# A fused attention and expert kernel: engine orders rewritten, key and query banks read together, the first expert block moved into the attention tail

## The chip, the cores and the metric

One core of one Trainium2 chip runs the program. The metric is device time in microseconds (us) of one execution. Three runs of the kernel before gave 836.26, 837.38 and 838.11 us; the median, 837.38 us, is the time before.

## What is computed

`x` has 4 sequences of 2048 tokens with 256 channels. The result is `x + attention(xn) + experts(xn)`, where `xn` is the layer norm of `x`:

```python
q = elu(xn @ Wq.T + bq) + 1;  k = elu(xn @ Wk.T + bk) + 1;  v = xn @ Wv.T + bv   # 16 heads of 16
kv = einsum('bthd,bthe->bhde', k, v)
out = einsum('bthd,bhde->bthe', q, kv) / clip(einsum('bthd,bhd->bth', q, k.sum(1)), 1e-6)
attention = out @ Wo.T + bo
combine = top-2 weights of softmax(xn @ Wg) over 8 experts, made to sum to 1
experts = sum over e of combine[:, e] * (relu(xn @ W1[e]) @ W2[e])
```

Each fp32 product is made in three passes of split parts (high by high, high by low, low by high).

## The kernel before, in words

**Main loop.** The 8192 tokens are 64 tiles of 128, in 16 groups of four. Each engine has its own program, a hand-written loop `for at in range(SLOTS)` over 97 slots; in slot `at` each engine does its share of tile `at` and of older work that has come due. Within a slot the order of an engine's statements is the order of its queue. Tables `STEADY` and `LAST` (L285-286) say how many slots after its group's start each step of the attention output comes: WEIGH (`q` by the key sums, DVE), SCALE (divide, DVE), TURN (transpose, PE), LEAD (high part, ACT), REST (low part, DVE), PROJECT (two pairs of tiles, PE), ADD (residual, two pairs, DVE). `STEADY` is 7, 8, 10, 11, 12, 13, 14 slots after slot `16 + 4g`; groups 11 to 15 use these numbers from a longer list, `LAST`, since the loop of tiles ends at slot 64. `SLOTS` runs on to 97: that is the tail.

**One tile.** PE makes keys and router logits into one PSUM bank (`ps_k`, L1147) and queries into the next (`ps_q`, L1150), six matmuls each. ACT takes `relu(-z)` and `relu(z)` of the key bank (L601, L603), copies the logits (L615), then does the same two relus of the query bank (L609, L610), and one exponential over both (L620). DVE adds (L774). PE may start the next tile's keys when the key bank has been read, and its queries when the query bank has. Two slots later PE adds keys by `xn` into `ps_g` (`sums`, L1162).

**Waits between the engines around this.** PE's `turn(n+1)` (L1132, first slot of a group) transposes the next group's `xn` into the bank `ps_t`, which queries use too, so it waits for DVE's REST of the same slot (L919). `turn_queries` (L1210) waits for DVE's `rest_of_xn` (L761) for the same reason. `output_projection(g, 1)` needs the bank `ps_o`, so it waits for DVE's ADD of pair 0 (L927) in the same slot. In DVE's loop (L1012-1063) these three stand behind `key_query`, the router's steps (`top_half`, `pick`, `weights`, `slots`) and `copy_sums`. In ACT's loop (L664-690) LEAD and `leading_xn` stand behind the tile's relus and exponential.

**Output projection.** For each tile the output bias goes into PSUM by a matmul with 2 rows (`ones_two` by `bo_both`, L1228), followed by six matmuls of 256 columns (L1121); two tiles are a pair, and 32 pairs are made.

**Router and POOL.** Each unit of 8 tiles gets slots in the experts' lists; POOL scatters its rows to DRAM with 16 indirect DMAs (L536; 28 for unit 5), between `inverse_deviation` for later groups. ACT's `normalize` (L588) overwrites a ring buffer of `xn`, so from group 6 on it waits until the scatters of the unit three before have landed.

**Experts.** 71 blocks of 256 rows: load w1 and rows (SP), split into parts (ACT L704, L699; DVE L1092, L1081), transpose (PE L1285), first layer `ps_h`, second layer `ps_y` of the block before, scale (ACT L715), scatter-add to the output (POOL L569). SP loads the first two blocks at slot 93 (L418); ACT, DVE and PE start on block 0 behind their loops, PE after it has waited for all of the attention (L1272-1275), since the expert stage reuses all eight PSUM banks: `ps_t, ps_kq, ps_g, ps_o, ps_m` take banks 0-1, 2-3, 4-5, 6, 7, and `ps_x, ps_h, ps_y` take 0-1, 2-5 (block parity 0 in 2-3) and 6-7.

## Time and profile before

| what | value |
|---|---|
| median of 3 runs | 837.38 us |
| the profiled execution, its own time | 835.38 us |
| its span, first to last instruction | 833.7 us |
| PE, DVE, ACT, POOL busy | 746.8, 516.3, 446.6, 425.0 us |
| mean granted TensorE clock | 0.945 of 2.4 GHz |
| chain that ended last, by engine | PE 76%, ACT 7%, DVE 7%, issue 5%, DMA 2%, POOL 2% |

In rows of a timeline the columns are start and duration in us, engine, line, operation, output and inputs with their shapes, count, and in brackets the idle time before with what ended it. A matmul's end is modelled: the next one often starts before it. "issue" is a wait that the profile shows no releaser for. PEld is the weight load, which overlaps PE.

### The profile page before, as it was taken

Reading aid. Unit: us, or ns where it says so; the run is one execution under the profiler, and the core shown is the slowest. Engines: PE = TensorE matmul, PEld = TensorE weight load, DVE = VectorE, ACT = ScalarE, POOL = GpSimd, SP = SyncE. Lnnn points to the kernel's source line nnn. Section 1 sums busy time; section 2 is a strip of 40 time slices with the busy share of each in tenths; the row PEclk is TensorE's granted clock in tenths of the full one; section 3 lists DMA queues with packets and bytes.
Section 4 is the critical chain, followed back from the end, with each engine's and each line's share of the span. In section 5 each row is a group of like instructions: output and inputs, shape, how many; then the busy total and the mean of one; then the engine's idle time right before and its main releaser. Section 6 shows DMA issues by size and latency. Waiting matters only on the chain.

```text
span 833.7 us, 19312 instructions
## 1 busy us (share of the span) xinstructions
PE 746.8 (90%) x5580; PEld 708.5 (85%) x5581; DVE 516.3 (62%) x1273; ACT 446.6 (54%) x1048; POOL 425.0 (51%) x388
## 2 busy tenths in 40 slices
PE   5897796978877985897999999999999999999992
PEld 4787786877777874777999999999999999999992
DVE  5675977767667568765556555565555656556550
ACT  5997865455554421114555555655556555565550
POOL 5257773627277547000555546555464554645544
PEclk9999989899989987698999999999999999999996
DMA  6245553424334324256777777777777677777753
GB/s 189 79 133 150 162 172 110 163 76 134 124 130 156 110 94 159 77 187 194 168 183 162 187 168 165 181 162 182 174 169 182 159 185 164 173 185 157 185 93 39
DMA packets 74578, 125.53 MB, mean 151 GB/s; under 512 B 8994, under 2 KB 32548, under 8 KB 74532
## 3 DMA queue, kind: packets, MB, share of 16 engines
q1 hardware_dynamic: 46132, 85.69, 32.6%
q0 software_dynamic: 27168, 37.70, 24.2%
q10 hardware_dynamic: 1232, 1.57, 0.6%
q8 instruction: 23, 0.38, 0.2%
q14 instruction: 23, 0.19, 0.1%
HBM read 78.86 MB, written 46.07 MB: 150 GB/s over the span
## 4 chain that ended last, share of the span: by engine, by line
PE 76%; ACT 7%; DVE 7%; issue 5%; DMA 2%; POOL 2%; SPq 0%; POOLq 0%; ACTq 0%; DVEq 0%
PE ps_h L1121 24%; PE ps_y L1121 24%; PE ps_o L1121 6%; PE ps_kq L1121 6%; PE ps_g L1162 4%; PE ps_x L1285 4%; PE ps_t L1210 2%; PE ps_t L1132 2%; PE ps_o L1228 2%; ACT xa L588 1%; DVE qs L919 1%; ACT kqf L609 1%; ACT kqf L601 1%; POOL rows_by_expert L536 1%; ACT kqf L620 1%
## 5 line engine op out<-in xcount | busy, mean ns | idle before, releaser
L569 POOL DMA_INDIRECT out<-ys,token_u x142 | 234.2, 1650 | 264.1 <-issue 99.8
L1121 PE MATMUL ps_y<-w2s,hts 128*128 x1704 | 220.9, 286 | 0.0
L1121 PE MATMUL ps_h<-xgs,w1b 128*128 128x256 f32 x1704 | 214.1, 282 | 2.8 <-DVE xgs L1081 2.8
L1121 PEld LDWEIGHTS ps_h<-xgs,w1b 128*128 128x128 f32 x1704 | 207.5, 190 | 3.4 <-DVE xgs L1081 3.4
L1121 PEld LDWEIGHTS ps_y<-w2s,hts 128*128 128x128 f32 x1704 | 208.2, 191 | 0.0
L536 POOL DMA_INDIRECT rows_by_expert<-xa,slot_u x124 | 132.0, 1064 | 89.1 <-DVE slot_u L857 44.4
L1092 DVE TENSOR_TENSOR w1b<-w1raw,w1b 128x512 fp32r<-128x512 f32 x142 | 97.5, 687 | 126.7 <-ACT w1b L704 126.7
L715 ACT ACTIVATE ys<-ps_y,factor 128x256 f32<-128x256 f32 x142 | 59.6, 471 | 131.4 <-PE ps_y L1121 131.4
L1121 PE MATMUL ps_kq<-wkq,xns 128*128 128x264 f32 (+1 forms) x768 | 117.0, 303 | 7.1 <-ACT logits L615 3.7
L1121 PEld LDWEIGHTS ps_kq<-wkq,xns 128*128 128x128 f32 x768 | 104.0, 195 | 13.6 <-issue 5.5
L1086 DVE SCALAR_TENSOR_TENSOR hts<-ps_h,hts 128x512 fp32r<-128x512 f32 x142 | 97.0, 683 | 5.1 <-ACT hts L709 5.1
L704 ACT CAST w1b<-w1raw 128x512 fp32r<-128x512 f32 x142 | 87.1, 614 | 13.3 <-DMA w1raw<-in_L_ffn_W 13.3
L709 ACT ACTIVATE hts<-ps_h 128x512 fp32r<-128x512 f32 x142 | 85.6, 602 | 5.6 <-PE ps_h L1121 4.1
L601 ACT ACTIVATE kqf<-ps_kq 128x256 f32<-128x256 f32 x64 | 25.2, 394 | 97.0 <-PE ps_kq L1121 97.0
L1162 PE MATMUL ps_g<-xa,kqf 128*128 128x257 f32 x256 | 72.8, 410 | 2.8 <-DVE gs L865 2.8
L774 DVE TENSOR_TENSOR kqf<-kqf,positive 128x512 f32<-128x512 f32 x64 | 43.9, 685 | 46.4 <-ACT kqf L620 46.4
L1081 DVE TENSOR_TENSOR xgs<-ps_x,xgs 128x512 fp32r<-128x512 f32 x71 | 49.1, 692 | 37.8 <-ACT xgs L699 37.8
L699 ACT CAST xgs<-ps_x 128x512 fp32r<-128x512 f32 x71 | 41.7, 587 | 53.1 <-PE ps_x L1285 53.1
L1162 PEld LDWEIGHTS ps_g<-xa,kqf 128*128 128x128 f32 x256 | 48.7, 210 | 7.7 <-issue 3.0
L1121 PE MATMUL ps_o<-ms,qs 128*128 128x256 f32 x276 | 51.8, 330 | 0.0
L1121 PEld LDWEIGHTS ps_o<-ms,qs 128*128 128x128 f32 x276 | 41.2, 218 | 6.8 <-issue 2.2
L1285 PE MATMUL ps_x<-ident,xg 128*128 128x128 f32 x284 | 42.7, 273 | 3.3 <-DMA xg<-rows_by_expert 3.3
(155 smaller groups left out, 787.1 us busy)
## 6 DMA issues: line engine op xcount, KB each, us to landing
w1raw<-in_L_ffn_W SPq DMA_DIRECT2D x71, 512.0 KB
xg<-rows_by_expert SPq DMA_DIRECT2D x71, 266.0 KB, 3.3
xr<-in_L_attn_x SPq DMA_DIRECT2D x32, 256.0 KB, 3.6
out<-xr SPq DMA_DIRECT2D x32, 256.0 KB, 2.5
xt<-in_L_attn_x SPq DMA_DIRECT2D x15, 512.0 KB
wraw<-in_L_ffn_W SPq DMA_DIRECT2D x14, 256.0 KB, 3.0
out<-ys,token_u POOLq DMA_INDIRECT x142, 4.4
rows_by_expert<-xa,slot_u POOLq DMA_INDIRECT x124, 2.9
```

What stands on the lines that cost most here:

```text
L536: pool.indirect_dma_start(pairs_dram, bass.IndirectOffsetOnAxis(ap=index, axis=0), xa[:, (2 * w + t // TILES) % XRING, t % TILES, :], None ...
L569: pool.indirect_dma_start(out_tokens, bass.IndirectOffsetOnAxis(ap=token_u[:, k, s:s + 1], axis=0), ys[:, k, s], None, compute_op=ALU.add) ...
L704: nc.scalar.copy(w1b[:, k % 2, u, :, HI], w1raw[:, k % 2, :, u * BLOCK:(u + 1) * BLOCK]).then_inc(w1_hi, 1)
L709: nc.scalar.activation(hts[:, k % 2, HI, 2 * u:2 * u + 2], ps_h[:, k % 2, u], ACT.Relu).then_inc(h_hi, 1)
L715: nc.scalar.activation(ys[:, k, s], ps_y[:, k % 2, s], ACT.Copy, scale=factor[:, k, s:s + 1]).then_inc(y_scaled, 1)
L774: nc.vector.tensor_tensor(key_and_query(i), key_and_query(i), positive[:, i % 2], ALU.add).then_inc(kq_ready, 1)
L1081: nc.vector.tensor_tensor(xgs[:, k % 2, LO], ps_x[:, k % 2], xgs[:, k % 2, HI].bitcast(F32), ALU.subtract).then_inc(xg_split, 1)
L1086: nc.vector.scalar_tensor_tensor(out=hts[:, k % 2, LO, 2 * u:2 * u + 2], in0=ps_h[:, k % 2, u], scalar=0.0, in1=hts[:, k % 2, HI, 2 * u:2 ...
L1092: nc.vector.tensor_tensor(w1b[:, k % 2, u, :, LO], w1raw[:, k % 2, :, u * BLOCK:(u + 1) * BLOCK], w1b[:, k % 2, u, :, HI].bitcast(F32), AL ...
L1121: ins = nc.tensor.matmul(out, stationary(s_), moving(m_), start=first and i == 0, stop=last and i == len(PASSES) - 1)
L1162: ins = nc.tensor.matmul(ps_g[:, h, 0:C + 1], key_row(i)[:, h * P:(h + 1) * P], xa[:, n % XRING, t, 0:C + 1], start=u == 0, stop=u == NT - 1)
L1285: ins = nc.tensor.transpose(ps_x[:, k % 2, h, s * P:(s + 1) * P], xg[:, k % 2, s, h * P:(h + 1) * P], ident[:, :])
```

## The change

Eight edits: (1) ACT reads key and query bank with one pair of relus, after both are made, and PE starts the next tile only after both relus and the logits copy; (2) the orders of ACT's and DVE's slots are rewritten; (3) DVE's tail is a loop of its own, with `tables()` at slot 65 instead of 68 and `rest_of_m(3)` at slot 75 instead of 72; (4) PE's `sums` go first in slots 64 and 65; (5) the bias is one matmul of 128 rows by 512 columns for both tiles of a pair (its other 126 rows are zero); (6) `ps_g` and `ps_kq` swap banks, so that `ps_h` of block 0 lies on `ps_g`, and block 0's transposes move to slot 90, with its splits in slots 89 and 91 of DVE; (7) SP loads the first two blocks at slot 82 instead of 93; (8) PE's and ACT's wait for the end of the attention moves behind, or into, block 0.

```diff
-        ps_t, ps_kq, ps_g, ps_o, ps_m = psums(
+        ps_t, ps_g, ps_kq, ps_o, ps_m = psums(
...
+        LAST_GROUP = NT + TILES * (GROUPS - 1)
+        FIRST_LOADS, FIRST_TURN = LAST_GROUP + LAST[WEIGH], LAST_GROUP + LAST[REST] + 1
@@ sync
-                if at == LAST_LOAD + 1:
+                if at == FIRST_LOADS:
                     a_ended(sp)
                     sp.wait_ge(table_ready, 4)
                     step(0, range(2))
@@ gpsimd
+            pool.memset(bo_both[:, :].bitcast(F32), 0.0).then_inc(consts_ready, 1)
...
-            pool.memset(ones_two[:, :].bitcast(F32), 1.0).then_inc(route_consts, 1)
+            pool.memset(ones_all[:, :].bitcast(F32), 1.0).then_inc(route_consts, 1)
@@ scalar
+            def signed_parts(i):
+                act.wait_ge(z_ready, i + 1)
                 wait(act, kx_used, i - KRING + 1)
...
+                nc.scalar.activation(key_and_query(i), ps_kq[:, :, 0:C], ACT.Relu, scale=-1.0).then_inc(negative_ready, 1)
+                wait(act, kq_ready, i - 1)
+                nc.scalar.activation(positive[:, i % 2], ps_kq[:, :, 0:C], ACT.Relu).then_inc(positive_ready, 1)
...
-                if at < TT:
-                    key_parts(at)
-                    copy_logits(at)
-                    query_parts_of(at)
-                    exponential(at)
                 if s is not None and v == 2:
                     copy_sums(s)
...
+                if w is not None and u == (1 if w < UNITS - 1 else 0):
+                    gate_exp(w)
                 g = attention(at, LEAD)
                 if g is not None:
                     leading_q(g)
                 if at < TT:
                     if t == 1 and n + 1 < GROUPS:
                         leading_xn(n + 1)
+                    signed_parts(at)
+                    copy_logits(at)
+                    exponential(at)
...
-            attention_ended(act)
...
+                    if first:
+                        act.wait_ge(o_ready, 2 * GROUPS)
                     leading_h(b, k, 0)
@@ vector
+                if at == FIRST_TURN - 1:
+                    for u in range(FU):
+                        rest_of_w1(0, 0, u)
+                if at == FIRST_TURN + 1:
+                    rest_of_xg(0, 0)
@@ tensor
             def keys_and_queries(i):
-                wait(pe, kneg_ready, i)
-                wait(pe, kpos_ready, i)
-                wait(pe, logits_copied, i)
-                project(i, ps_k[:, 0:KG], slice(0, KG)).then_inc(zk_ready, 1)
                 wait(pe, negative_ready, i)
                 wait(pe, positive_ready, i)
+                wait(pe, logits_copied, i)
+                project(i, ps_k[:, 0:KG], slice(0, KG))
                 project(i, ps_q[:, 0:C], slice(KG, KG + C)).then_inc(z_ready, 1)
...
+                nc.tensor.matmul(bank, ones_all[:, :], bo_both[:, :].unsqueeze(1).to_broadcast([P, 2, C]), start=True, stop=False)
                 for a_ in range(2):
-                    nc.tensor.matmul(bank[:, a_], ones_two[:, :], bo_both[:, :], start=True, stop=False)
...
+                if at >= TT and at - LAG < TT:
+                    sums(at - LAG)
+                if at == FIRST_TURN:
+                    turn_gathered(0, 0, 0)
...
-            attention_ended(pe)
-            pe.wait_ge(logits_copied, TT)
-            pe.wait_ge(kq_ready, TT)
+            pe.wait_ge(g_copied, 2 * B)
...
                     first_layer(b, k, p, 0)
                     first_layer(b, k, p, 1)
+                    if not earlier:
+                        attention_ended(pe)
+                        pe.wait_ge(logits_copied, TT)
+                        pe.wait_ge(kq_ready, TT)
                     if not (last and k == count - 1):
                         turn_gathered(b + 1, (k + 1) % STEP, p + (k + 1) // STEP)
```

DVE's new order within a slot below 64 is: REST, ADD pair 0, ADD pair 1, `key_query(at-1)`, `copy_sums` (v 2), `mask_kv` (v 6), `rest_of_xn` (t 2), `rest_of_m` (v 8), `top_half` and `pick` (u 0), `weights` (u 1), `slots` (u 2), `tile_stats` and `tile_moments` (t 2), `rest_of_ffn`, the other `top_half`, WEIGH, SCALE; v, u and t are the slot within 16, 8 and 4. From slot 64 on it is: `key_query`, `top_half`, `pick`, `weights` (slot 64), `slots` (65), `mask_kv` (70), REST, `copy_sums` (66), ADD pair 0, SCALE, ADD pair 1, `tables()` (65), `rest_of_m` (75), WEIGH, then the splits of block 0 (89 and 91).

## Rows read from the trace of the kernel before

**Rows 1.** Busy time by stage; columns: stretch, length, engines, granted clock, DMA share, GB/s.

```profile
17.00:69.00 52.00, 47.75 (x340) 43.31 (x339) 35.64 (x142) 48.61 (x145) 23.15 (x30) 1.00 0.39 122
69.00:110.00 41.00, 31.57 (x200) 29.00 (x199) 34.05 (x111) 27.40 (x79) 32.78 (x38) 0.89 0.47 147
110.00:286.00 176.00, 148.59 (x941) 133.26 (x940) 121.36 (x354) 92.81 (x266) 97.99 (x111) 0.91 0.39 129
...
303.00:374.00 71.00, 56.64 (x281) 45.20 (x281) 54.12 (x118) 9.30 (x19) 17.63 (x16) 0.78 0.37 122
374.00:390.00 16.00, 10.17 (x63) 9.56 (x64) 8.29 (x16) 6.19 (x12) 0.00 (x0) 0.79 0.69 225
390.00:815.00 425.00, 425.00 (x3609) 425.00 (x3608) 243.05 (x483) 242.74 (x482) 226.31 (x137) 1.00 0.73 168
```

**Rows 2.** Who waited for whom: total us, times, longest.

```profile
PE ps_t L1132 <- DVE qs L919: 17.4, 8, 4.2
...
PE ps_o L1228 <- DVE xr L927: 11.6, 5, 3.9
```

**Rows 3.** Timeline, two such waits, at 219 us and at 145 us.

```profile
219.00 1.28 DVE L919 TENSOR_TENSOR qs<-ps_t,qs 128x512 fp32r<-128x512 f32 x2
...
220.38 1.94 PE L1132 MATMUL ps_t<-ident,xa 128*128 128x128 f32 x8 [2.83 <-DVE qs L919]
...
145.68 0.55 PE L1228 MATMUL ps_o<-bo_both,ones_two 2*128 2x256 f32 x1 [3.87 <-DVE xr L927]
```

**Rows 4.** Timeline, bias matmuls and products of one pair at full clock.

```profile
296.14 0.38 PE L1228 MATMUL ps_o<-bo_both,ones_two 2*128 2x256 f32 x1
...
296.45 0.97 PE L1121 MATMUL ps_o<-ms,qs 128*128 128x256 f32 x6
...
297.36 0.38 PE L1228 MATMUL ps_o<-bo_both,ones_two 2*128 2x256 f32 x1
```

**Rows 5.** Timeline, one tile's projection and its reading; the next projection's start.

```profile
30.70 1.79 PE L1121 MATMUL ps_kq<-wkq,xns 128*128 128x264 f32 x12
...
31.83 0.39 ACT L601 ACTIVATE kqf<-ps_kq 128x256 f32<-128x256 f32 x1 [0.66 <-PE ps_kq L1121]
...
32.54 0.38 ACT L609 ACTIVATE kqf<-ps_kq 128x256 f32<-128x256 f32 x1
...
33.60 1.09 ACT L596 ACTIVATE xns<-ps_t 128x512 fp32r<-128x512 f32 x2
...
78.93 0.16 ACT L615 COPY logits<-ps_kq 128x8 f32<-128x8 f32 x1
...
79.29 1.68 PE L1121 MATMUL ps_kq<-wkq,xns 128*128 128x264 f32 x12 [1.25 <-ACT logits L615]
```

**Rows 6.** Timeline, first and last of unit 0's 16 scatters; ACT behind them.

```profile
49.30 1.24 POOL L536 DMA_INDIRECT rows_by_expert<-xa,slot_u  x1 [8.73 <-ACT xa L588]
...
74.67 1.08 POOL L536 DMA_INDIRECT rows_by_expert<-xa,slot_u  x1 [0.16 <-issue]
...
77.41 1.09 ACT L588 ACTIVATE xa<-xt,shift,rstd 128x256 f32<-128x256 f32 x2 [5.45 <-issue]
```

**Rows 7.** Timeline, the tail and the start of the experts.

```profile
329.43 1.97 PE L1210 MATMUL ps_t<-ident,kqf 128*128 128x128 f32 x8 [6.99 <-DVE kqf L912]
...
337.51 0.69 DVE L886 TENSOR_TENSOR ms<-ps_m,ms 128x512 fp32r<-128x512 f32 x1 [4.32 <-ACT ms L641]
...
372.80 0.97 PE L1121 MATMUL ps_kq<-ms,qs_last 128*128 128x256 f32 x6
...
377.03 0.89 PE L1285 MATMUL ps_x<-ident,xg 128*128 128x128 f32 x4 [3.26 <-DMA xg<-rows_by_expert]
...
379.32 5.23 PE L1121 MATMUL ps_h<-xgs,w1b 128*128 128x256 f32 x24 [1.40 <-DVE xgs L1081]
...
389.67 3.11 PE L1121 MATMUL ps_y<-w2s,hts 128*128 x24
```

**Rows 8.** DMA of the residual tile: us from issue to landing, minimum, median, maximum.

```profile
DMA to landing us min/median/max: 2.0/3.3/7.7
```

More of the change, by code:

```diff
@@ L681, in _ @@
                     leading_q(g)
-                if w is not None and u == (1 if w < UNITS - 1 else 0):
-                    gate_exp(w)
                 if at < TT:
@@ L1016, in _ @@
                 last_unit = w == UNITS - 1
-                if 0 <= at - 1 < TT:
-                    key_query(at - 1)
+                if at >= TT:
+                    continue
+                g = attention(at, REST)
+                if g is not None:
+                    rest_of_q(g)
+                g = attention(at, ADD)
+                if g is not None:
+                    add_attention(g, 0)
+                g = attention(at, ADD, 1)
+                if g is not None:
+                    add_attention(g, 1)
+                if at > 0:
+                    key_query(at - 1)
+                if s is not None and v == 2:
+                    copy_sums(s)
+                if s is not None and v == 6:
+                    mask_kv(s)
+                if t == 2 and n + 1 < GROUPS:
+                    rest_of_xn(n + 1)
+                if s is not None and v == 8:
+                    rest_of_m(s)
                 if w is not None and u == 0:
@@ L1021, in _, with rest_of_xg, rest_of_w1 @@
                     pick(w)
-                if s is not None and v == 8:
-                    rest_of_m(s)
-                if w is not None and u == (0 if last_unit else 1):
+                if w is not None and u == 1:
                     weights(w)
-                if w is not None and u == (1 if last_unit else 2):
+                if w is not None and u == 2:
                     slots(w)
-                if s is not None and v == 2:
-                    copy_sums(s)
+                if t == 2 and n + 3 < GROUPS:
+                    tile_stats(n + 3, range(TILES))
+                    tile_moments(n + 3)
+                if at % 2 == 1 and at // 2 < CHUNKS:
+                    rest_of_ffn(at // 2)
+                if at % UT == 5:
+                    top_half(at // UT, 0)
+                g = attention(at, WEIGH)
+                if g is not None:
+                    weigh(g)
+                g = attention(at, SCALE)
+                if g is not None:
+                    invert(g)
+                    scale(g)
+            def rest_of_xg(b, k):
+                dve.wait_ge(xg_hi, b + 1)
+                nc.vector.tensor_tensor(xgs[:, k % 2, LO], ps_x[:, k % 2], xgs[:, k % 2, HI].bitcast(F32), ALU.subtract
+                                        ).then_inc(xg_split, 1)
+            def rest_of_w1(b, k, u):
+                dve.wait_ge(w1_hi, FU * b + u + 1)
+                nc.vector.tensor_tensor(w1b[:, k % 2, u, :, LO], w1raw[:, k % 2, :, u * BLOCK:(u + 1) * BLOCK],
+                                        w1b[:, k % 2, u, :, HI].bitcast(F32), ALU.subtract).then_inc(w1_split, 1)
+            for at in range(TT, SLOTS):
+                s, v = sequence_end(at)
+                last, past = UNITS - 1, at - TT
+                if past == 0:
+                    key_query(TT - 1)
+                    top_half(last, 1)
+                    pick(last)
+                    weights(last)
+                if past == 1:
+                    slots(last)
+                if v == 6 and s == B - 1:
+                    mask_kv(s)
                 g = attention(at, REST)
@@ L1032, in _ @@
                     rest_of_q(g)
-                if at < TT and t == 2 and n + 1 < GROUPS:
-                    rest_of_xn(n + 1)
+                if past == 2:
+                    copy_sums(B - 1)
                 g = attention(at, ADD)
@@ L1037, in _ @@
                     add_attention(g, 0)
-                g = attention(at, SCALE) if at >= TT else None
+                g = attention(at, SCALE)
                 if g is not None:
@@ L1044, in _ @@
                     add_attention(g, 1)
-                if s is not None and v == 6:
-                    mask_kv(s)
-                if at < TT:
-                    if t == 2 and n + 3 < GROUPS:
-                        tile_stats(n + 3, range(TILES))
-                        tile_moments(n + 3)
-                    if at % 2 == 1 and at // 2 < CHUNKS:
-                        rest_of_ffn(at // 2)
-                if at < TT and at % UT == 5:
-                    top_half(at // UT, 0)
+                if past == 1:
+                    tables()
+                if v == 11 and s == B - 1:
+                    rest_of_m(s)
                 g = attention(at, WEIGH)
@@ L1057, in _ @@
                     weigh(g)
-                g = attention(at, SCALE) if at < TT else None
-                if g is not None:
-                    invert(g)
-                    scale(g)
-                if at == TT + 4:
-                    tables()
+                if at == FIRST_TURN - 1:
[3 more added lines that the diff above has]
+                    rest_of_xg(0, 0)
             dve.wait_ge(table_ready, 4)
```

66 lines of the change are left out of this document (21 added, 45 removed).

## The prediction

> **What bounds the kernel now.** I read the windows by stage first [rows 1]. From 390 to 815 us PE is busy for 425.0 of 425 us at clock 1.00: the expert stage is bound by PE, and no edit takes an instruction out of it, so it is only moved. What can be won lies before 390. There are four stretches. From 17 to 69 us (slots 0 to 18) ACT is busy for 48.6 of 52 us, at 2.9 us a tile. From 69 to 110 (to slot 27) PE is idle for 9.4 us at clock 0.89. From 110 to 286 (32 slots, 5.5 us each) PE is busy for 148.6 of 176 us at clock 0.91, while DVE is busy for only 121.4 and ACT for 92.8: no engine is full, so engines wait for each other in turn. From 303 to 374, the tail, PE has 56.6 of 71 us at clock 0.78.
>
> The list of waits says who these are [rows 2]: PE waits 17.4 us at its `xn` transposes for DVE's low part of the queries, and 11.6 us at the bias matmul for DVE's ADD. The timeline shows both [rows 3]. In each DVE is busy with other queued work, not with what PE wants: the REST at 219.00 stood behind `key_query` and the router's steps, and PE waited 2.83 us; the ADD stood behind `slots` and `copy_sums`, and PE waited 3.87 us. After gaps like these PE runs at its lower level (1.2 GHz), which is the 0.91 of [rows 1]. So the middle stretch is lost to queue order, and the price of a wait is paid twice.
>
> **Middle stretch, order of DVE and ACT: about -29 us.** PE's 148.6 busy us contain slow work. A mean clock of 0.91 over 176 us means 15.8 us of clock missing; part of it falls on idle time, so I take 12 us of it as longer work: 136.6 us at full clock. To this come three things.
> - Bias. Today each pair has two bias steps; from the start of one to the first product is 296.45 - 296.14 = 0.31 us, while six products take 297.36 - 296.45 = 0.91, or 0.152 us for 256 columns [rows 4]. One matmul of 512 columns by 128 rows is not in the trace. Bounds: 0.15 (as one product) and 0.62 (as today). I take 0.30, twice a product, since it streams twice a product's columns and is as full as they are. That is 0.62 - 0.30 = 0.32 us a pair, 16 pairs: -5 (bounds 0 and -7.5).
> - Joint relus. Before, PE could overwrite the key bank while the query bank was read. Now project, read, project is a chain. ACT starts on the key bank 31.83 - 30.70 = 1.13 us after the projection starts; the query half adds about 0.85: 1.98. The two relus become 512 columns wide; a pair of that width takes 1.09 us together with its tail, 0.5 each in succession (line 596): 1.0 [rows 5]. From the start of the logits copy to PE's next projection 79.29 - 78.93 = 0.36. Sum 3.33 us a tile. What hides it is PE's other work: the projection's 12 matmuls at 0.152 are 1.8, the four of `sums` 0.6, eight transposes 0.9 (half of the 1.94 us at the lower level in [rows 3]), a pair 2 x (0.31 + 0.91) - 0.32 = 2.1. So the first slot of a group (1.8 + 0.9 + 0.6 = 3.3) just covers it, the second and third (with a pair each) do, and the fourth (2.4) leaves 0.9. That is 8 groups by 0.9: +7. ACT's own load hardly changes: two relus of 256 columns with the logits copy take 32.54 - 31.83 = 0.71, so four are about 1.1, against 1.0.
> - Waits that stay. REST and ADD are now DVE's first work in their slots, LEAD and `leading_xn` stand before the relus in ACT's: each is ready before PE has finished the slot's projection. But DVE's work is uneven: 121.4 us over 32 slots are 3.8 a slot, REST alone is 1.28, and all of the router's steps fall into a few of each eight slots, one of them PE's shortest but one (3.3); DVE catches up over the next. I allow 1 us a group: +8.
>
> 136.6 - 5 + 7 + 8 = 147 us in place of 176. DVE with 121.4 and ACT with 92.8 us of work fit. The term lies between -12 (waits only halve) and -36 (no wait left).
>
> The Trainium skill (Perfetto Trace Analysis, "Optimizing Tensor Performance") asks that matmul groups rotate through PSUM banks so that one is emptied while the next is computed. By it the joint reading is a step back, as the 3.33 us chain says; it is what the slower rival below is made of.
>
> **First 27 slots: +3 us.** Here PE has no pairs to hide the chain, so a tile takes 3.33 instead of 2.9, over 18 slots +7.5 us. But today ACT then stands idle for 5.45 us until unit 0's scatters have landed [rows 6]: 16 scatters run from 49.30 to 74.67, and ACT goes on at 77.41. They start when slot 10 is reached, 10 x 0.42 = 4 us later than now, so this wait takes in over half of the delay, and unit 1's scatters, which POOL does without a pause behind unit 0's, take in some more at slot 26. Left: +3. If POOL absorbs all it is 0; if nothing, 27 x 0.42 = +11. In the last five slots, 286 to 303, one uncovered slot of the kind above adds +1.
>
> **Tail: -4.3 - 1.3 us.** PE waits 6.99 us for a SCALE that stands behind `tables()` [rows 7]. `tables()` only moves from slot 68 to 65, and ADD and `copy_sums` wait for it instead: 0. DVE waits 4.32 us for the last sequence's matrix at 337.51 with REST and SCALE of later groups queued behind: moved to slot 75 that idle time goes, and the tail from there is DVE's chain: -4.3 (bounds 0 and -6). The last four pairs, which PE makes in one piece, save 4 x 0.32 = 1.3. The early sums cost nothing: PE waits there for the router anyway.
>
> **Start of the experts: -7 us.** PE's last product ends at 372.80 + 0.97 = 373.77; it waits 3.26 us for rows, then 1.40 for the split, runs the first layer slowly (5.23 us), and starts the second layer at 389.67: 15.9 us later [rows 7]. With the first transposes, splits and loads hidden in the tail the path is transposes 0.6, first layer 3.1 (as the second layer's row, 24 matmuls at full clock), transposes 0.6, a wait for block 1's split of 1.4 as now, first layer 3.1: 8.8. Gain 7 (bounds 3 and 9). Cover for the splits is PE's last four pairs, some 8 us; DVE's three operations there, 2.1 us, stand in gaps. SP issues 1.5 MB of loads (two times 512 and 266 KB) eleven slots earlier, ahead of the residual tiles that need 3.3 us, at worst 7.7, to land [rows 8]; with a ring of three an ADD can be late: +1 (0 to +4).
>
> **Sum.** -29 + 3 + 1 - 4.3 - 1.3 - 7 + 1 = -36.6 us. The profiled execution took 835.38 us (span 833.7, 1.7 around it), 2.0 less than the median, 837.38; nothing in the terms scales with that, so I set the change against the median: 837.4 - 36.6 = 800.8, forecast **800 us**.
>
> **Rivals.**
> - *DVE's order only moves the waits.* REST first delays `key_query`, so `sums` and SCALE come late, and the router's long slots leave PE idle as before, half the waits stay. For it: DVE has 83% of the forecast's 147 us, and each PE gap over some 3 us also costs clock. Against: DVE idles a third of that stretch now. The middle term becomes -14: 816 us. Chance 0.19.
> - *Bias and early block don't do what they say.* The merged matmul costs as much as the two, and the loads hold up the residual tiles by what the early block gains: -36.6 + 5 + 1.3 + 7 = -23.3, 814 us. Chance 0.10. The first half of this is also a rule: in the Trainium skill (TensorE: Matmul & The Clock Gate, "Back-to-back issue gap") the time goes by columns, about 109 ns for 256 and 216 for 512, so that merging alone gives nothing. The 0.31 us against 0.152 of [rows 4] speaks against it.
> - *Slower: the chain of projection and reading isn't hidden.* At every tile PE waits from the end of the projection to the logits copy, 3.33 - 1.8 = 1.5 us, if `sums` and pairs are not ready when it stands there, since DVE or the `gate_exp` that now stands ahead of ACT's relus is late. In the middle stretch that is 32 x 1.5 = 48 us in place of 7: -36.6 + 41 = +4, 842 us. It decides from 1.4 us a tile on ((36.6 + 7) / 32). Against: pairs and transposes depend on work slots older. Chance 0.04.
> - My forecast has 0.67.
>
> **Range and chances.** The terms' bounds added give 785 to 830; both milder rivals lie inside. I give 786 to 821. Faster by over 0.2% (1.7 us, about what a measurement of this kernel can tell) 0.95, within 0.2% 0.01, slower 0.04.
>
> **What would show it.** Right: in the waits PE's L1132 and bias rows nearly gone; the eight middle groups at 18 to 19 us each instead of 22; clock near 0.98 there; relu pairs of some 0.6 us per instruction; tiles in the first stretch 3.3 us apart, an idle ACT before `normalize` at slot 18 of under 3 us; first layer of block 0 right behind the last pair and at full clock. Wrong: a new PE wait for the relus in more than one slot of four, ACT waiting at `gate_exp`, DVE waiting for residual tiles, or an idle PE of over 3 us anywhere between slots 27 and 60.

## The result and the profile after

The changed kernel takes 783.66 us (median of 4 runs, 781.13 to 784.32); the kernel before takes 836.82 us on the same chip. The ratio is 0.9357, 95% interval 0.9333 to 0.9382: 53 us faster. The forecast was 800 us with a range of 786 to 821: the direction was right, the gain of 37 us was too small, and the range missed by 2.3 us.

The profiled execution has a span of 782.2 us (before 833.7). The windows by stage of the kernel after, with the columns of [rows 1]:

```profile
17.00:75.00 58.00, 51.45 (x350) 45.48 (x350) 39.56 (x153) 47.66 (x112) 25.89 (x35) 1.00 0.38 115
75.00:112.00 37.00, 29.46 (x199) 26.73 (x200) 28.89 (x102) 26.47 (x61) 26.87 (x34) 0.95 0.44 143
112.00:244.00 132.00, 125.08 (x939) 117.56 (x938) 122.99 (x359) 89.77 (x206) 95.11 (x104) 1.00 0.52 166
...
258.00:330.00 72.00, 44.60 (x295) 40.11 (x295) 56.56 (x121) 11.89 (x23) 29.02 (x27) 0.86 0.50 166
330.00:345.00 15.00, 12.20 (x80) 12.20 (x81) 8.62 (x19) 6.03 (x12) 1.10 (x1) 0.77 0.58 174
345.00:760.00 415.00, 415.00 (x3525) 415.00 (x3524) 237.90 (x474) 236.88 (x473) 224.58 (x136) 1.00 0.74 170
```

The third row is the middle stretch; it is cut 2.7 us wider than the 32 slots, which take 129.3 us (table below) in place of 176 [rows 1], at granted clock 1.00 in place of 0.91. Note DVE in this row: 123 of 132 us, 93%. It is nearly a second bound there now. PE is at 95%. Of the two waits of [rows 2] the one for ADD is gone from this stretch, and the one for REST, at the `xn` transposes, fell from 17.4 us to 4.2; the rest of PE's idle time is a wait for the reading of the two banks. From the list of waits:

```profile
PE ps_t L1155 <- issue: 4.2, 4, 1.2
PE ps_kq L1144 <- ACT logits L608: 2.6, 5, 0.6
```

The list names no releaser for the first, but the timeline does: the transposes start 0.1 us after DVE's REST has ended.

```profile
114.78 1.28 DVE L910 TENSOR_TENSOR qs<-ps_t,qs 128x512 fp32r<-128x512 f32 x2
...
116.16 1.06 PE L1155 MATMUL ps_t<-ident,xa 128*128 128x128 f32 x8 [1.20 <-issue]
```

The same events mark the stages in each kernel: the starts of ACT's exponential of slots 27, 59 and so on (one a slot, line 612 after), and the start of the first `ps_y` matmul (second layer, block 0). This table is worked out from the timelines; the last row is the sum up to there.

```
us                        before   after   change   forecast
start of slot 0             18.9    20.4     +1.5   }
slots 0 to 18               51.6    55.5     +3.9   } +3
slots 18 to 27              41.3    37.0     -4.3   }
slots 27 to 59             175.7   129.3    -46.4   -29
slots 59 to 63              14.9    14.8     -0.1   +1
slot 63 to first ps_y       87.3    81.7     -5.6   -11.6
first ps_y                 389.7   338.8    -50.9   -36.6
```

(Counted by ACT's first relus instead of exponentials the middle is 176.2 and 129.3, -46.8.) So the miss lies in the middle stretch, which gained 17 us more than forecast, while the end gained 6 us less. Behind the first `ps_y` nothing changed (444.0 and 443.4 us).

Three readings of the timeline after. First, a tile in the first stretch:

```profile
35.12 0.60 ACT L601 ACTIVATE kqf<-ps_kq 128x512 f32<-128x512 f32 x1
35.62 0.59 ACT L603 ACTIVATE positive<-ps_kq 128x512 f32<-128x512 f32 x1
36.10 0.17 ACT L608 COPY logits<-ps_kq 128x8 f32<-128x8 f32 x1
...
38.12 0.60 ACT L601 ACTIVATE kqf<-ps_kq 128x512 f32<-128x512 f32 x1 [1.32 <-PE ps_kq L1144]
```

The chain that the forecast put at 3.33 us a tile takes 3.0 here (35.12 to 38.12), with ACT idle for 1.32 of it. Over the first 18 slots a tile takes 55.5 / 18 = 3.1 us, and ACT waits for PE at 11 of them, 10.3 us in all. Second, a pair, to be held against [rows 4]:

```profile
184.00 0.40 PE L1248 MATMUL ps_o<-bo_both,ones_all 128*128 128x512 f32 x1
184.24 1.58 PE L1144 MATMUL ps_o<-ms,qs 128*128 128x256 f32 x12
185.66 0.38 PE L1183 MATMUL ps_g<-xa,kqf 128*128 128x257 f32 x1
```

The bias takes 0.24 us and the twelve products 1.42, which is 0.118 each, not 0.152: the products became faster too, though nothing in them was changed. The timeline of the kernel before, in windows so narrow that it merges no neighbours that differ, says which ones:

```profile
295.94 0.28 PE L1121 MATMUL ps_kq<-wkq,xns 128*128 128x256 f32 x1
296.14 0.38 PE L1228 MATMUL ps_o<-bo_both,ones_two 2*128 2x256 f32 x1
296.45 0.38 PE L1121 MATMUL ps_o<-ms,qs 128*128 128x256 f32 x1
296.67 0.40 PE L1121 MATMUL ps_o<-ms,qs 128*128 128x256 f32 x2
```

From start to start: the matmul ahead of the bias step (the last of a projection) takes 0.20 us, the bias step 0.31, the first product behind it 0.22, and each one further away 0.12. So 0.152 is the mean of four products at 0.12 and two at 0.21 to 0.22. Third, the tail, where PE's idle times of 9.5, 5.2 and 3.2 us stand, with SP's queue:

```profile
274.83 0.77 PE L1248 MATMUL ps_o<-bo_both,ones_all 128*128 128x512 f32 x1 [9.51 <-DVE xr L918]
...
304.78 0.41 SPq L397 DMA_DIRECT2D w1raw<-in_L_ffn_W  x1
...
308.23 0.34 SPq L404 DMA_DIRECT2D xg<-rows_by_expert  x1
308.62 0.91 SPq L393 DMA_DIRECT2D out<-xr  x2
314.57 0.96 SPq L388 DMA_DIRECT2D xr<-in_L_attn_x  x2
...
318.05 0.69 DVE L918 TENSOR_TENSOR xr<-ps_kq,xr 128x512 f32<-128x512 f32 x1 [6.53 <-DMA xr<-in_L_attn_x]
318.88 0.77 PE L1248 MATMUL ps_kq<-bo_both,ones_all 128*128 128x512 f32 x1 [5.16 <-DVE xr L918]
...
325.73 2.98 PE L1144 MATMUL ps_h<-xgs,w1b 128*128 128x256 f32 x24
328.24 0.69 DVE L918 TENSOR_TENSOR xr<-ps_kq,xr 128x512 f32<-128x512 f32 x1 [3.20 <-DMA xr<-in_L_attn_x]
332.80 5.49 PE L1144 MATMUL ps_h<-xgs,w1b 128*128 128x256 f32 x24 [3.16 <-DVE xgs L1053]
```

SP issues the experts' first four loads from 304.78 to 308.6. The store of a residual tile that was ready at 304.8 is issued behind them, at 308.62; that store frees the ring slot for the load at 314.57, and DVE, then PE, wait for it. The wait in the queue is only a part of this. The second of the two stores, issued at 309.09, needed 6.1 us to land (over the whole trace the median is 3.1):

```profile
DMA to landing us min/median/max: 6.1/6.1/6.1
```

Block 0's first layer runs right behind the last pair (325.73), at full clock. Block 1's split waits for an ADD whose residual tile is late (328.24), PE waits 3.16 us for the split, and this first layer then takes 5.49 us instead of 2.98.

### The profile page after: what moved, and what is told of

Read it like the earlier page. It is cut to its first block, busy times and chain, and to the rows that moved or that the text cites. A ratio compares the mean times of both kernels' runs of the same rounds, so it can differ in the third digit from the quotient of the medians.

```text
span 782.2 us, 18988 instructions
## 1 busy us (share of the span) xinstructions
PE 704.7 (90%) x5548; PEld 680.8 (87%) x5549; DVE 513.2 (66%) x1273; ACT 436.9 (56%) x920; POOL 430.7 (55%) x389
## 4 chain that ended last, share of the span: by engine, by line
PE 77%; DVE 7%; issue 5%; DMA 4%; ACT 4%; POOL 1%; SPq 1%; POOLq 0%; DVEq 0%; ACTq 0%
PE ps_y L1144 26%; PE ps_h L1144 26%; PE ps_kq L1144 10%; PE ps_g L1183 4%; PE ps_x L1266 4%; PE ps_o L1144 4%; PE ps_t L1155 2%; DMA out<-xr 1%; PE ps_t L1231 1%; ACT kqf L601 1%; DMA xt<-in_L_attn_x 1%; DMA out<-ys,token_u 1%; POOL rows_by_expert L534 1%; DMA xr<-in_L_attn_x 1%; PE ps_o L1248 1%
## 5 line engine op out<-in xcount | busy, mean ns | idle before, releaser
L1058 DVE TENSOR_TENSOR w1b<-w1raw,w1b 128x512 fp32r<-128x512 f32 x142 | 97.5, 687 | 123.6 <-ACT w1b L694 123.6
L534 POOL DMA_INDIRECT rows_by_expert<-xa,slot_u x124 | 137.4, 1108 | 59.4 <-issue 32.8
L1144 PE MATMUL ps_kq<-wkq,xns 128*128 128x264 f32 (+1 forms) x768 | 113.7, 298 | 17.8 <-ACT logits L608 13.4
L1144 PEld LDWEIGHTS ps_kq<-wkq,xns 128*128 128x128 f32 x768 | 101.3, 192 | 29.3 <-issue 14.1
L601 ACT ACTIVATE kqf<-ps_kq 128x512 f32<-128x512 f32 x64 | 38.3, 598 | 61.5 <-PE ps_kq L1144 61.4
L1183 PE MATMUL ps_g<-xa,kqf 128*128 128x257 f32 x256 | 67.6, 388 | 0.0
L1183 PEld LDWEIGHTS ps_g<-xa,kqf 128*128 128x128 f32 x256 | 44.7, 193 | 3.9 <-issue 0.2
L612 ACT ACTIVATE kqf<-kqf 128x512 f32<-128x512 f32 x64 | 42.0, 656 | 0.0
L586 ACT ACTIVATE xa<-xt,shift,rstd 128x256 f32<-128x256 f32 x64 | 35.0, 609 | 6.5 <-POOL shift L468 3.6
```

Of the source, the lines that this page charges most:

```text
L534: pool.indirect_dma_start(pairs_dram, bass.IndirectOffsetOnAxis(ap=index, axis=0), xa[:, (2 * w + t // TILES) % XRING, t % TILES, :], None ...
L601: nc.scalar.activation(key_and_query(i), ps_kq[:, :, 0:C], ACT.Relu, scale=-1.0).then_inc(negative_ready, 1)
L1058: nc.vector.tensor_tensor(w1b[:, k % 2, u, :, LO], w1raw[:, k % 2, :, u * BLOCK:(u + 1) * BLOCK], w1b[:, k % 2, u, :, HI].bitcast(F32), AL ...
L1144: ins = nc.tensor.matmul(out, stationary(s_), moving(m_), start=first and i == 0, stop=last and i == len(PASSES) - 1)
L1183: ins = nc.tensor.matmul(ps_g[:, h, 0:C + 1], key_row(i)[:, h * P:(h + 1) * P], xa[:, n % XRING, t, 0:C + 1], start=u == 0, stop=u == NT - 1)
```

## The experiments

Each kernel was timed beside the kernel before on the same chip (836.4 to 837.7 us in the five series). Ratios are to it. The kernel after is at 0.9357 (0.9333 to 0.9382).

**The bias.** Three kernels change only the matmul of the bias in the kernel after; `b_bias` puts the new one into the kernel before.

```
- matmul(bank, ones_all[:, :], bo_both[:, :] twice, start=True)    # after: one, 128 rows, 512 columns
+ for a_: matmul(bank[:, a_], ones_all[0:2, :], bo_both[0:2, :])   # a_bias_2x_k2
+ matmul(bank, ones_all[0:2, :], bo_both[0:2, :] twice)            # a_bias_1x_k2
+ for a_: matmul(bank[:, a_], ones_all[:, :], bo_both[:, :])       # a_bias_2x_k128
```

> The kernel after, with the bias of a pair put back to two matmuls of 256 columns and 2 rows each. Theory 'rows' (a matmul of 2 rows between matmuls of 128 rows slows them too): a pair takes 2.4 us again instead of 1.74, products 0.15 us each instead of 0.118. The eight middle groups have 12 such pairs where PE is busy for 125 of 132 us, so 12 x 0.69 = 8 us come back there; in the tail part of it lies in waits: +7 to +10 us against the kernel after, about 792. Theory 'number' (two matmuls instead of one, rows don't matter) expects the same here. Theory 'bias is small', as in my prediction (0.32 us a pair): +3 to +5 us, about 788.

> The kernel after, with one bias matmul of 512 columns, but of 2 rows instead of 128. Theory 'rows': the pair takes 2.2 to 2.4 us and the time is +5 to +10 us against the kernel after. Theory 'number': the pair stays at 1.74 us and the time at 783.

> The kernel after, with two bias matmuls of 256 columns and 128 rows each. Theory 'rows': the pair stays at 1.7 to 1.8 us, time 783 to 784. Theory 'number': the pair takes 2.1 to 2.4 us and the time is +5 to +10 us.

> The kernel before with the new bias alone (one matmul of 512 columns by 128 rows), orders, relus and tail as before. Pair 1.74 us instead of 2.43. Theory 'work is the limit': 12 to 16 pairs by 0.69 us = -8 to -11 us against the kernel before, 826 to 829. Theory 'queue order is the limit' (PE waits for DVE and ACT in the middle stretch, so saved work turns into waiting): -1 to -4 us, 833 to 836, with longer waits in PE's rows for the low part of the queries and for ADD, and perhaps a lower clock.

Measured: two matmuls of 2 rows 796.58 us (0.9519, 0.9498 to 0.9540), +13 against after; one of 2 rows 787.44 (0.9405, 0.9385 to 0.9425), +4; two of 128 rows 781.60 (0.9348, 0.9326 to 0.9369), the same as one. The kernel before with the new bias 818.48 (0.9790, 0.9766 to 0.9813), -18. These expectations miscount the pairs of the middle: there are 16 of the 32, not 12. The signs came as the theory 'rows' had them, the sizes didn't: +13 where it had +7 to +10, +4 where it had +5 to +10, and `b_bias` gained more than either of its theories allowed (-11 at most); 12 us of its 18 lie in the middle stretch (175.7 to 163.8). Timeline of PE with two matmuls of 2 rows:

```profile
176.37 0.38 PE L1249 MATMUL ps_o<-bo_both,ones_all 2*128 2x256 f32 x1
176.68 0.98 PE L1144 MATMUL ps_o<-ms,qs 128*128 128x256 f32 x6
177.58 0.38 PE L1249 MATMUL ps_o<-bo_both,ones_all 2*128 2x256 f32 x1
177.89 0.97 PE L1144 MATMUL ps_o<-ms,qs 128*128 128x256 f32 x6
178.70 0.27 PE L1231 MATMUL ps_t<-ident,kqf 128*128 128x128 f32 x1
```

with one matmul of 2 rows:

```profile
185.27 0.50 PE L1248 MATMUL ps_o<-bo_both,ones_all 2*128 2x512 f32 x1
185.69 1.69 PE L1144 MATMUL ps_o<-ms,qs 128*128 128x256 f32 x12
187.22 0.38 PE L1183 MATMUL ps_g<-xa,kqf 128*128 128x257 f32 x1
```

and with two of 128 rows:

```profile
184.00 0.28 PE L1249 MATMUL ps_o<-bo_both,ones_all 128*128 128x256 f32 x1
184.12 0.88 PE L1144 MATMUL ps_o<-ms,qs 128*128 128x256 f32 x6
184.83 0.28 PE L1249 MATMUL ps_o<-bo_both,ones_all 128*128 128x256 f32 x1
184.94 0.87 PE L1144 MATMUL ps_o<-ms,qs 128*128 128x256 f32 x6
185.65 0.38 PE L1183 MATMUL ps_g<-xa,kqf 128*128 128x257 f32 x1
```

From a pair's start to what follows it: 2.33, 1.95 and 1.65 us, and 1.66 in the kernel after. A bias matmul of 256 columns takes 0.31 us with 2 rows and 0.12 with 128. So it is the number of rows, and merging two matmuls of 128 rows gives nothing. The neighbours show the same in all of these traces at full clock (medians from start to start): the matmul ahead of one with 2 rows takes 0.21 us and the first behind it 0.22, be it one or two a pair, 256 or 512 columns; with 128 rows both take 0.12. In all, a matmul of 2 rows costs 0.38 us more than one of 128 with the same columns (0.09 + 0.19 + 0.10), so a pair with two of them, the matmul ahead included, costs 0.77 us more. What in the engine makes the change of rows dear is not shown. The Trainium skill (TensorE: Matmul & The Clock Gate, "Back-to-back issue gap") says that the gap behind an isolated matmul goes by columns, by its formula about 109 ns for 256 and 216 for 512. Among matmuls of 128 rows this trace agrees (0.12 and 0.24). The rival built on it called the bias worthless; it isn't, since the old matmuls had 2 rows.

**The orders.** `a_old_dve` and `a_old_act` put one engine's old order back into the kernel after (for DVE below slot 64); `b_orders` puts both new orders into the kernel before and nothing else.

```
  DVE, a slot below 64, new: REST, ADD 0, ADD 1, key_query, copy_sums, mask_kv, rest_of_xn, ...
+ a_old_dve:                 key_query, top_half, pick, rest_of_m, weights, slots, copy_sums, REST, rest_of_xn, ADD 0, ADD 1, ...
  ACT, new:                  copy_sums, copy_turned, leading_m, gate_exp, LEAD, leading_xn, relus, logits, exp
+ a_old_act:                 relus, logits, exp, copy_sums, copy_turned, leading_m, LEAD, gate_exp, leading_xn
```

> The kernel after, with DVE's order of work below slot 64 put back; everything else stays. Theory 'DVE's order made the middle gain': REST and ADD stand behind key_query and the router's steps again, PE's waits at the xn transposes and at the bias matmul come back (17 and 12 us before), the middle 32 slots take 155 to 165 us instead of 132, time 808 to 818. Theory 'the bias made most of it': 140 us there, time 788 to 793.

> The kernel after, with ACT's order put back (relus, logits and exp first in a slot, LEAD, leading_xn and gate_exp behind them); everything else stays. Theory 'ACT's order matters': the high parts come 1 to 2 us later, behind relus that wait for PE's projection, and REST, which now stands first in DVE's slot, holds up DVE with it: +10 us or more, 795 to 805. Theory 'DVE's order alone carries it': within 3 us of 783.

> The kernel before with the new orders of DVE (below slot 64) and ACT alone; four relus, old bias, old tail. Theory 'orders made most of the middle gain': the middle 32 slots take 140 to 150 us instead of 176, time 805 to 815. Theory 'orders and bias are needed together' (each alone is swallowed by the other's waits): 160 us or more there, time 820 or above.

Measured: 807.08 us with DVE's old order (0.9649, 0.9624 to 0.9674), +23; 798.51 with ACT's (0.9554, 0.9528 to 0.9579), +15; the kernel before with both new ones 795.89 (0.9515, 0.9498 to 0.9532), -41. The first two add up to nearly the third. Windows of the middle stretch, `b_bias` first, then `b_orders`:

```profile
111.00:275.00 164.00, 134.99 (x928) 126.89 (x927) 119.66 (x353) 93.05 (x267) 96.28 (x109) 0.92 0.41 138
```

```profile
111.00:246.00 135.00, 134.31 (x943) 121.14 (x942) 118.80 (x354) 94.05 (x267) 92.31 (x98) 1.00 0.48 159
```

With the orders alone PE is busy for 134.3 of 135 us at clock 1.00: hardly a wait is left. This gain is larger than the theory expected (140 to 150 us there, 805 to 815 in all). With the bias alone PE waits as before, 17.4 us for the low part of the queries and 11.5 for ADD, and the clock stays at 0.92. With DVE's old order in the kernel after a part of it comes back:

```profile
112.00:266.00 154.00, 129.97 (x924) 120.45 (x924) 119.35 (x353) 88.65 (x204) 93.21 (x105) 0.97 0.44 145
```

**Orders and bias together, without joint relus, tail and early block.**

> The kernel before with the new orders below slot 64 and the new bias, but four relus, the old tail and the old start of the experts. Beside it stands the kernel after with four relus (774.3), which differs by the tail and the early block alone. Theory 'orders and bias carry the middle' : b_orders took 795.9 and the bias takes 12 x 0.69 = 8 us of the middle and up to 2.8 in the tail: 785 to 788; tail and early block are then worth 10 to 14 us together (my prediction: 4.3 + 7 - 1 = 10.3). Theory 'the bias is swallowed once the orders are right': 793 or more.

Measured: 779.99 us (0.9323, 0.9308 to 0.9339). The kernel before with two of the parts is as fast as the whole change or a little faster (expected: 785 to 788). Its middle stretch:

```profile
111.00:241.00 130.00, 123.59 (x925) 117.91 (x926) 120.24 (x357) 93.55 (x265) 92.12 (x99) 0.99 0.52 166
```

The bias took 10.7 us of PE's work out (134.3 to 123.6; 16 pairs by 0.68 to 0.77 would be 11 to 12), but the stretch got only 5 us shorter: DVE is busy for 120.2 of 130 us there, and the rest became waiting. In all the bias is worth 15.9 us on top of the orders, 18 without them, and costs 13 when taken from the kernel after.

**The joint relus.**

```
- activation(key_and_query, ps_kq both banks, Relu, scale=-1), activation(positive, both banks, Relu)
+ a_split_relu: two relus on ps_k, logits, two relus on ps_q, each bank released by itself
```

> The kernel after, with key and query bank emptied by two relus each (four of 256 columns) and released one by one, as before the change. Theory 'joint relus cost' (my prediction: +0.4 us a tile over slots 0 to 17, and an uncovered chain in one slot of four later): slots 0 to 18 are 4 to 7 us shorter, the middle stretch 0 to 7 us shorter, the time -3 to -10 us, 774 to 780. Theory 'joint relus help' (ACT saves two instructions a tile and DVE and PE wait less): the time +3 us or more. Theory 'neither' (the chain is hidden by PE's other work): within 2 us of 783.

Measured: 774.25 us (0.9244, 0.9221 to 0.9267), 9.4 less than after. ACT reads a tile so:

```profile
35.10 0.38 ACT L600 ACTIVATE kqf<-ps_kq 128x256 f32<-128x256 f32 x1 [0.28 <-PE ps_kq L1153]
35.38 0.38 ACT L602 ACTIVATE positive<-ps_kq 128x256 f32<-128x256 f32 x1
35.65 0.17 ACT L614 COPY logits<-ps_kq 128x8 f32<-128x8 f32 x1
35.81 0.38 ACT L608 ACTIVATE kqf<-ps_kq 128x256 f32<-128x256 f32 x1
36.09 0.38 ACT L609 ACTIVATE positive<-ps_kq 128x256 f32<-128x256 f32 x1
```

It starts on the key bank while PE still fills the query bank, and waits 0.28 us in place of 1.32; over the first 18 slots ACT's waits for PE are 1.4 us in place of 10.3. Slots 0 to 18 take 50.5 us and not 55.5, slots 18 to 27 40.2 and not 37.0 (ACT waits 4.97 us there for the scatters in place of 2.92, so some is given back), 27 to 63 140.9 and not 144.1, the stretch to the first `ps_y` 79.3 and not 81.7. The joint relus are the part of the change that costs. This is what the Trainium skill asks for (Perfetto Trace Analysis, "Optimizing Tensor Performance": rotate banks, so that one is emptied while the next is filled), and the two kernels agree with it, by 9.4 us.

**Tail and early block.** In the kernel with orders and bias, one operation of DVE's tail order is moved:

```
-                if s is not None and v == 8:      # above slot 64
-                    rest_of_m(s)
+                if v == 11 and s == B - 1:
+                    rest_of_m(s)
```

> The kernel before with the new orders and bias (780.0 us), and of the reworked tail only the last sequence's low part of its matrix moved from slot 72 to slot 75 in DVE's order. In that kernel DVE waits 3.0 us for it at 285.3, where the kernel before waited 4.3, and PE 2.9 us at its next transposes. Theory 'DVE's chain sets the tail' (my prediction's -4.3): -3 us, 777. Theory 'the tail waits for residual tiles anyway' : DVE's idle time only moves to the ADDs that wait for DMA (2.0 and 3.0 us there): within 1 us of 780.

Measured: 775.63 us (0.9273, 0.9254 to 0.9292), -4.4; from slot 63 to the first `ps_y` 80.1 us and not 84.3. (The profiled middle stretches of these two differ by 3 us, 127.2 and 130.5, though nothing there was edited: so far one profiled execution can be trusted for a stretch, and the medians may hold some of it too.) The kernel with all the rest of tail and early block but four relus (`a_split_relu`) is at 774.25: the early block and the other moves of the tail bring 1.4 us by the medians, not 6, and with intervals that overlap (0.9254 to 0.9292 and 0.9221 to 0.9267) even that is not clear of noise.

The other kernels ask why. `a_half_loads` issues block 1's loads nine slots later, `a_loads_90` all four at slot 90, `a_tables_66` has `tables()` behind the next ADD.

```
+ a_half_loads:  at slot 82 step(0, range(1)), at slot 91 step(0, range(1, 2))
+ a_loads_90:    FIRST_LOADS = LAST_GROUP + LAST[REST] + 1
+ a_tables_66:   if past == 2: tables()     (behind ADD 0, in place of past == 1)
+ a_spread:      slots 82 to 85: load_w1(0), load_rows(0), load_w1(1), load_rows(1), behind the slot's stores
+ a_xr4:         XR = 4
+ a_all:         four relus, a_spread, a_xr4, a_tables_66
+ a_all_tables65: a_all without a_tables_66
```

> The kernel after, where SP issues at slot 82 only the loads of block 0 and those of block 1 nine slots later. Theory 'the loads hold up the residual tiles' (after shows DVE's ADD waiting 6.5 and 3.2 us for a residual tile's DMA, and PE behind it 5.2 and 3.2 us): with half the bytes in front, these waits fall to 0 to 3 us together and the time is -3 to -6 us against the kernel after, 777 to 780. Theory 'the residual tile is late by itself' (its own issue, not the bytes ahead of it): the waits stay, time 782 to 784, or above where block 1's rows now come late.

> The kernel after, with all of the first expert loads issued at slot 90 instead of 82, behind the last residual tiles. Theory 'the loads hold up the residual tiles': the waits of ADD for DMA (6.5 and 3.2 us) go, but the rows are needed at slot 90 to 91 and now land about there plus 3 to 6 us, so that PE waits 2 to 5 us for them at the first transposes: 780 to 786 in all. Theory 'the residual tile is late by itself': ADD's waits stay and the late rows come on top, 786 or more.

> The kernel after, with DVE's tables behind the next ADD (slot 66) instead of ahead of it (slot 65). After has PE idle for 9.5 us while DVE works on tables from 265.9 to 273.4. Theory 'its place costs' : PE gets the bank before the tables and does one pair (1.7 us) and what stands behind it beside them; idle time 6 to 8 us instead of 9.5, time -2 to -4 us, 779 to 781. Theory 'DVE's chain sets the tail' (it is busy for 56 of 72 us there): PE's idle time only comes later, within 1.5 us of 783.

Measured: 782.81, 784.13 and 780.82 us (0.9362, 0.9362 and 0.9338, intervals up to 0.004 to each side): none can be told from the kernel after. With half the loads the first wait fell to 2.1 us, but the second half then made a later ADD wait 7.4. With late loads ADD waits no longer for that DMA, but PE waits 8.1 us for the rows at its transposes. With `tables()` later, PE's wait of 9.5 us became one of 2.2 and one of 6.6 at the next turn of the queries, which fits the theory that DVE's chain sets that stretch. The gain of 3 to 6 us expected of half the loads did not come; for `a_loads_90` the theory of the loads had 780 to 786 and ADD's waits gone, as measured, though PE's wait for the rows was longer than its 2 to 5 us.

> The kernel after, with the four first load issues of the experts in four slots (82 to 85), one in each, behind the slot's stores and residual loads. After has them in a row from 304.78 to 308.6 us; the store of the ADD that ended at 304.8 is issued only at 308.62, its ring slot's next tile is issued at 314.57, and DVE waits 6.53 us for it. Theory 'SP's queue' : that store goes out 3.8 us earlier, the wait of 6.5 us falls to 2 to 3 us and the time by 3 to 5 us, 779 to 781. Theory 'ring or bytes': the wait of 5 us or more stays or moves to the next pairs, time 782 to 784.

> The kernel after, with a ring of four residual tiles instead of three, so that a tile's load no longer waits for the store of the third one before it. Theory 'the ring' : store (3.0 us to land) and load (3.3 us) no longer stand in a chain with every third ADD; ADD's waits for DMA (6.5 and 3.2 us, and 1 to 2 us elsewhere) go, PE's 5.2 and 3.2 us of idle time with them: -5 to -9 us, 775 to 779. Theory 'bytes' (rows and weights in front of the tile on the DMA engines): a wait of 2 us or more stays at the pair behind the loads, time -1 to -4 us.

> The kernel after with four relus again, a ring of four residual tiles, the first loads spread over four slots, and tables behind the next ADD. If the parts add up: 774.3 (four relus) - 5 to -8 (ring and loads) - 0 to -3 (tables): 764 to 770. If the four relus gained the same idle time in the tail that the ring gains: 770 to 773.

> The kernel with four relus, a ring of four residual tiles and spread loads, with tables at its place of the kernel after (slot 65). Against the same with tables one slot later (769.7 us). Theory 'its place costs PE 2 us or more': 772 or more. Theory 'DVE's chain is the same either way' (there PE waits 8.0 us for the low part of the keys instead of 9.7 us for ADD): within 1.5 us of 769.7.

Measured: spread issues 780.95 us (0.9318, 0.9298 to 0.9339), ring of four 778.82 (0.9309, 0.9282 to 0.9336), all together 769.73 (0.9185, 0.9162 to 0.9208), the same with `tables()` at slot 65 770.90 (0.9220, 0.9201 to 0.9238). SP's queue with spread issues:

```profile
304.27 0.41 SPq L397 DMA_DIRECT2D w1raw<-in_L_ffn_W  x1
304.72 0.47 SPq L393 DMA_DIRECT2D out<-xr  x1
305.95 0.35 SPq L404 DMA_DIRECT2D xg<-rows_by_expert  x1
307.28 0.34 SPq L393 DMA_DIRECT2D out<-xr  x1
```

The stores now go out between the loads. DVE's waits of 6.5 and 3.2 us become 1.0, 0.9, 3.3, 1.2 and 3.3: five in place of two, and 9.7 us in all in both kernels. With the longer ring:

```profile
314.29 0.69 DVE L918 TENSOR_TENSOR xr<-ps_kq,xr 128x512 f32<-128x512 f32 x1 [4.09 <-DMA xr<-in_L_attn_x]
```

4.1 and 2.0 us stay, 6.1 in all, and the tile that DVE waits 4.1 us for took 7.1 us to land, from its issue at 307.21 behind the loads. So what lies on the DMA engines has a part in any order of the queue. The parts of queue and ring are not shown: the single gains, 2.7 and 4.8 us, are at the edge of what these intervals separate, and `a_bias_2x_k128`, whose queue and ring are those of the kernel after, shows 6.8 us of such waits in its trace, not 9.7. In the kernel with four relus, ring and spread issues together bring 3.4 us more (774.25 to 770.90; intervals 0.9221 to 0.9267 and 0.9201 to 0.9238 overlap a little), and `tables()` nothing that can be told. The early block is worth some 5 us then, near what was forecast. `a_all`, at 769.73 us, beats the kernel after by 14 us and the kernel before by 67.

## Why the prediction was right or wrong

The parts, each as a difference of two medians:

```
us                                     forecast   measured
orders of DVE and ACT                     -31.4      -40.9   before to b_orders
bias (5 + 1.3)                             -6.3      -15.9   b_orders to b_orders_bias
joint relus (7 + 3 + 1)                   +11         +9.4   a_split_relu to after
rest_of_m                                  -4.3       -4.4   b_orders_bias to b_ob_rest_m
early block, late residual tiles           -6         -1.4   b_ob_rest_m to a_split_relu
sum                                       -37        -53
```

The middle stretch alone, which the forecast put at 147 us, took 129.3: PE works for 122.9 us where the forecast had 136.6 - 5 = 131.6, and stands idle for 6.4 where it had 7 + 8 = 15. So the miss of 17 us there is half work and half waits.

- **Orders: the mechanism was right, the size too small.** The forecast had 136.6 us of PE's work at full clock, and measured is 134.3. It failed at the waits that stay ("I allow 1 us a group: +8"): with the orders alone 0.7 us are left (134.3 busy of 135), in the kernel after 4.2 for REST. "Each is ready before PE has finished" holds for ADD; REST is late in four groups of eight, by 1 us. That the clock comes back once the gaps go was right: 0.91 to 1.00.
- **Bias: this term was mis-sized, beyond its own bound.** The step that failed is the price of a pair, 0.32 us. Its first part was near: the two bias steps of 0.62 us became one of 0.24 (forecast 0.30). But the products beside them were left at 0.152 us, as if their time were that of any product. In [rows 4] the two at the ends of each six stand next to a 2-row matmul and take 0.20 to 0.22; the four between take 0.12. With 128 rows all take 0.12, which is worth another 0.39 us a pair: 0.77, not 0.32. And there are 32 pairs: 14 lie behind slot 63, of which the forecast took four, though -5 us of the 13.5 by which the two spans differ come from there. The bounds of the middle had 7.5 us at most, since they moved the price of the bias steps alone. That the 128 rows matter was named ("as full as they are") but not followed to the neighbours; merging the two matmuls, which the price was built on, gives nothing.
- **Joint relus: right in sum, not in place.** Tiles come 3.1 us apart, not 3.33, and slot 27 starts 1.1 us later than before (2.1 later than with four relus), forecast +3; ACT's idle time ahead of `normalize` at slot 18 fell from 5.45 us to 2.92, as it said. In the middle the uncovered chain costs 1.8 us, not 7, by one trace of each kernel (129.3 and 127.5).
- **Tail:** DVE's wait for the last sequence's matrix was worth what it said. "`tables()` only moves: 0" holds for the time, though the idle time it makes is 9.5 us and not 7.0.
- **Early block: the path was right, the late residual tile under-priced.** The transposes and the first layer of block 0 do run ahead. From the end of PE's last product to the first `ps_y` the forecast has 8.8 us in place of 15.9. With four relus it is 8.5 (322.54 to 331.04); in the kernel after it is 13.1, since the last residual tile is late and block 1's first layer starts after idle times of 0.3 and 3.2 us and takes 5.5. What failed is "+1 (0 to +4)" for that tile: PE is idle for 5.2 and 3.2 us in the kernel after and for 6.0 with four relus. The prediction named SP and the ring, but took the landing time as it was (3.3 us, at worst 7.7), while behind the loads a store needed 6.1 us to land and only then freed the ring slot for the next load.
- **Range.** Its lower end, 786, was already the sum of the good bounds (the bad ones add up to 837, not 830). They were too narrow since the middle's -36 ("no wait left") kept +7 for the relus and at most 7.5 for the bias. Measured are 122.9 to 123.6 us of PE's work and 120 of DVE's in stretches of 127 to 131 us; that DVE's work now holds them there is likely, but not shown.

None of the rivals came true. "DVE's order only moves the waits" fell with `b_orders`. "Bias and early block don't do what they say" was wrong in its first half and mostly right in its second. The slower rival's chain exists, but the joint relus cost 9.4 us in the whole kernel, not 48 in the middle.

Open: how the remaining waits of ADD split between queue, ring and DMA traffic; why a change of rows slows the matmuls beside it; whether a second queue for the stores would end the waits. The Trainium skill (Perfetto Trace Analysis, "DMA Optimizations") suggests one engine for input transfers and another for output. The store held for 3.8 us behind four load issues speaks for it; that the sum of the waits stayed at 9.7 us in `a_spread`, where the stores go out between the loads, speaks against it. It was not tried.

## What to carry to other kernels

Where no engine is full and waits go round, look at what stands ahead of the late operation in its queue: two orders alone gave 41 of the 53 us, and gave the clock back as well. When one matmul in a stream has another shape, compare its neighbours' time with the same product elsewhere in the trace before pricing the change, one by one, since a mean over six hides the two that are slow. A transfer moved earlier must be counted against every store behind it in the queue and against the landing times beside it. And a part of a change that costs (here the joint relus, 9.4 us) stays hidden in a gain of 53 until it is undone alone.

## What the runs showed of the hardware

- A matmul of 2 rows (256 columns) between matmuls of 128 rows takes 0.31 us, one of 128 rows 0.12. The matmul ahead of it takes 0.21 in place of 0.12 and the first behind it 0.22; those further away are not touched. From a pair's start to what follows it: 2.33 against 1.65 us.
- ACT's relu of 512 columns from two banks takes 0.60 us, 0.5 in succession; two of 256 columns 0.38 each, 0.28 in succession. By these figures joint reading saves ACT 0.1 us a tile; in the first 18 slots it made a tile 3.1 us long in place of 2.8.
- With no wait left PE ran at granted clock 1.00 for 135 us, and with waits of at most 1.2 us, 6.8 in all, at 1.00 for 132; with 29 us of waits in 164 (`b_bias`), the longest 4.2, at 0.92.
- A store of 256 KB issued right behind 1.5 MB of loads landed after 6.1 us; the median store of that kernel lands after 3.1.
